# Masked attention over a graph: mask folds spread over a ring of five buffers, plain fp32 products in one group, a one-step lift on GpSimd, two row buffers

**Profiler page.** How to read it: one execution, slowest core, us unless ns; L and a number is a source line. 1 busy time by engine, 2 the same in 40 slices (tenths; PEclk the granted TensorE clock), 3 DMA queues, 4 the chain that set the end, 5 groups by cost and what they waited for, 6 DMA issues and landing times. The chain is left out here.

```text
span 953.4 us, 11134 instructions
## 1 busy us (share of the span) xinstructions
PE 779.8 (82%) x3406; PEld 547.9 (57%) x3406; DVE 699.9 (73%) x944; ACT 560.0 (59%) x856; POOL 383.5 (40%) x437
## 2 busy tenths in 40 slices
PE   5999999999999798979798896666444487998954
PEld 4788888888877686767687653333122243443422
DVE  5999999886557575767689775677989888982602
ACT  5788888787885766666665752233222623556652
POOL 1000000055555544646455731012335634888810
PEclk9999999999999999999999897868767788999977
DMA  8999999968987859686864845574566976999970
GB/s 343 415 417 416 416 416 411 395 233 260 312 281 241 297 190 319 216 290 220 294 217 155 220 132 164 158 212 123 170 188 171 286 204 199 253 291 287 285 206 22
DMA packets 100229, 246.06 MB, mean 258 GB/s; under 512 B 5810, under 2 KB 59220, under 8 KB 83796
## 3 DMA queue, kind: packets, MB, share of 16 engines
q1 hardware_dynamic: 90624, 178.28, 52.3%
q0 software_dynamic: 9216, 67.11, 25.9%
q10 hardware_dynamic: 340, 0.08, 0.0%
HBM read 174.15 MB, written 20.97 MB: 205 GB/s over the span
## 5 line engine op out<-in xcount | busy, mean ns | idle before, releaser
L898 DVE TENSOR_TENSOR adjT_low<-ps,adjT_high 128x512 fp32r<-128x512 f32 x256 | 171.9, 684 | 71.4 <-ACT adjT_high L823 70.5
L409 POOL TENSOR_SCALAR turned<-adjT_high 128x512 f32<-128x512 f32 x128 | 83.7, 654 | 334.6 <-ACT adjT_high L823 318.3
L823 ACT ACTIVATE adjT_high<-ps 128x512 fp32r<-128x512 f32 x256 | 151.2, 599 | 105.3 <-PE ps L620 102.6
L1045 DVE SCALAR_TENSOR_TENSOR nearest<-pens,minus_dst,nearest 128x1024 f32<-128x1024 int8 x96 | 138.6, 1444 | 43.6 <-DMA pens<-mask_dram 39.0
L898 DVE TENSOR_TENSOR split_low<-work,split_high 128x1024 fp32r<-128x1024 f32 x128 | 156.1, 1225 | 18.6 <-ACT split_high L720 7.6
L651 PE MATMUL ps<-late_rows,values 128*128 128x512 f32 x256 | 127.4, 653 | 39.0 <-ACT late_rows L810 32.7
L620 PE MATMUL ps<-ident,work 128*128 128x128 f32 x1024 | 156.6, 277 | 0.0
L720 ACT ACTIVATE split_high<-work 128x1024 fp32r<-128x1024 f32 x128 | 135.4, 1061 | 36.0 <-PE ps L489 28.4
L524 PE MATMUL ps<-adjT_high,split_high 128*128 128x512 f32 x256 | 125.7, 491 | 32.7 <-DVE adjT_low L898 32.6
L620 PEld LDWEIGHTS ps<-ident,work 128*128 128x128 f32 x1024 | 130.0, 143 | 34.0 <-issue 5.3
L810 ACT ACTIVATE late_rows<-late_rows,bias_dst 128x1024 f32<-128x1024 f32 x64 | 70.2, 1139 | 99.8 <-DMA late_rows<-mask_dram 99.8
(11 more groups left out here) (104 smaller groups left out, 966.9 us busy)
## 6 DMA issues: line engine op xcount, KB each, us to landing
work<-in_adj SPq DMA_DIRECT2D x64, 1024.0 KB, 10.6
work<-in_adj SPq DMA_DIRECT2D x32, 2048.0 KB, 8.2
late_rows<-mask_dram POOLq DMA_DIRECT2D x32, 1024.0 KB, 6.9
work<-mask_dram POOLq DMA_DIRECT2D x32, 1024.0 KB, 6.6
mask_dram<-mask SPq DMA_DIRECT2D x64, 256.0 KB, 6.6
pens<-mask_dram SPq DMA_DIRECT2D x64, 256.0 KB, 3.8
x_rows<-in_x SPq DMA_DIRECT2D x32, 64.0 KB, 7.6
x_rows<-in_x SPq DMA_DIRECT2D x8, 256.0 KB, 3.9
```

Source lines behind the costliest of these rows:

```text
L409: nc.gpsimd.tensor_scalar(clipped, adjT_high[:, k % 4, :].bitcast(fp32), TINY, 0.0, ALU.min, ALU.max)\
L823: nc.scalar.activation(adjT_high[:, k % 4, :], ps[:, k % 4, :], ACT.Copy)\
L898: return nc.vector.tensor_tensor(low, whole, high.bitcast(fp32), ALU.subtract)
L1045: taken = nc.vector.scalar_tensor_tensor(rows, pen, here, rows, ALU.add, ALU.min)
```

**Starting point.**

| what | value |
|---|---|
| time, median of 2 runs | 951.17 us (948.95 to 953.4) |
| profiled execution: its time, its span | 955.14 us, 953.4 us |
| TensorE matmul, VectorE, ScalarE, GpSimd busy, share of the span | 82%, 73%, 59%, 40% |
| low parts of stage two (L898, 128x512) | 256, mean 684 ns |
| products of stage two (L524, 128x512) | 3 x 256, mean 400, 403 and 491 ns |
| products of the attention (L651, fp32, 128x512) | 512 records, means 653 and 625 ns |
| folds over chunks 0 to 2 (L1045) | 96, mean 1444 ns; idle before them 43.6 us, 39.0 of it until a mask came from DRAM |
| chain that ended last, largest shares | GpSimd 14%, issue 13%, DMA 4% |

**Computes.**

```python
def _L0_gnn_ref(x, evals, evecs, t):            # evecs is adj
    x_spec = jnp.einsum('nk,nc->kc', evecs, x)
    coefs = jnp.exp(-evals * t_eff)[:, None]
    return jnp.einsum('nk,kc->nc', evecs, coefs * x_spec)

def _L1_gnn_ref(x, adj, W, a):
    Wh = x @ W
    e_src, e_dst = Wh @ a[:d_out], Wh @ a[d_out:]
    e = leaky_relu(e_src[:, None] + e_dst[None, :], 0.2)
    e = jnp.where((adj > 0) | eye, e, NEG_INF)
    return softmax(e, axis=1) @ Wh

x = _layernorm(x + _L0_gnn_ref(x, L0_gnn_evals, adj, L0_gnn_t))
x = _layernorm(x + _L1_gnn_ref(x, adj, L1_gnn_W, L1_gnn_a))
```

**Change tried.** The folds get seven places for masks instead of two: `turned_pens` (three) and `nearest_pens` (two) lie in memory that is free for a part of the time. In stage two a ring of five is used, and 29 pairs are folded there instead of 21. In the last group of stage two the turned tile is kept whole and multiplied once in plain fp32. GpSimd lifts twelve tiles of a chunk instead of ten, by one subtraction, after a Relu on ScalarE (`bend`). Twelve lifts of chunk 0 stand inside the last group instead of eight. The rows that are written out have two buffers.

```diff
-    POOL_TILES = tuple(t for t in range(TILES) if t % 3 == 2)
+    POOL_TILES = tuple(t for t in range(TILES) if t % 5 in (2, 4))
...
-        4: chunk_tasks(0, (4, 5)) + chunk_tasks(1, (0, 1, 2)),
-        5: chunk_tasks(0, (6, 7)) + chunk_tasks(1, (3, 4, 5)),
-        6: chunk_tasks(0, (8, 9)) + chunk_tasks(1, (6, 7, 8)),
-        7: chunk_tasks(0, (10, 11)),
+        4: chunk_tasks(0, (4, 5)) + chunk_tasks(1, range(5)),
+        5: chunk_tasks(1, (5,)) + chunk_tasks(0, (6, 7)) + chunk_tasks(1, (6, 7)),
+        6: chunk_tasks(0, (8, 9)) + chunk_tasks(1, (8, 9)) + chunk_tasks(2, range(4)),
+        7: chunk_tasks(0, (10, 11)) + chunk_tasks(1, (10, 11)) + chunk_tasks(2, (4,)),
     }
     FIRST_TASKS = chunk_tasks(0, range(12, 16))
-    NEXT_TASKS = chunk_tasks(1, range(9, 16))
-    LATE_TASKS = {1: chunk_tasks(2, range(16)) + chunk_tasks(3, range(6)), 2: chunk_tasks(3, range(6, 16))}
+    NEXT_TASKS = chunk_tasks(1, range(12, 16))
+    LATE_TASKS = {1: chunk_tasks(2, range(5, 16)) + chunk_tasks(3, range(5)), 2: chunk_tasks(3, range(5, 16))}
...
+    FOLD_STEPS = {
+        2: (10, 14, 18, 22),
+        3: (10, 14, 18, 22),
+        4: tuple(range(4, 32, 2)),
+        5: tuple(range(8, 28, 2)),
+        6: tuple(range(0, 32, 2)),
+        7: (4, 5, 6, 7, 8, 11, 14, 15, 19, 23),
+    }
...
+    def pen_place(n):
+
+        if n < IN_BACK - len(BACK_TASKS[GROUPS - 1]):
+            return n % 5
+        if n < IN_FIRST:
+            return (0, 1, 4)[n % 3]
+        if n < IN_NEXT:
+            return (0, 1, 5, 6)[n % 4]
+        return (2, 3, 0, 1, 5, 6)[(n - IN_NEXT) % 6]
...
+    def whole(g, k):
+
+        return g == GROUPS - 1
...
             def lift(c, t):
 
-                n = (c - 1) * len(POOL_TILES) + POOL_TILES.index(t)
-                pool.wait_ge(probs_used, (c - 1) * TILES + t + 1)
+                pool.wait_ge(bent, (c - 1) * len(POOL_TILES) + POOL_TILES.index(t) + 1)
                 pool.wait_ge(shift_kept, c)
-                nc.gpsimd.tensor_scalar(score_tile(t), slope_src[:, c * CHUNK:(c + 1) * CHUNK], slope_dst[:, t:t + 1],
-                                        -FAR, ALU.min, ALU.max).then_inc(bent, 1)
-                pool.wait_ge(bent, n + 1)
-                nc.gpsimd.tensor_tensor(halves(score_tile(t)), halves(score_tile(t)), shift_rows[:, c % 2, :, :],
-                                        ALU.add)\
-                    .then_inc(lifted_pool, 1)
+                nc.gpsimd.tensor_tensor(halves(score_tile(t)), base_rows[:, c % 2, :, :], halves(score_tile(t)),
+                                        ALU.subtract).then_inc(lifted_pool, 1)
...
-            EARLY_ADDS = (11, 13, 17, 21)
+            EARLY_ADDS = (11, 15, 19, 23, 27, 31)
...
+                if whole(g, m):
+                    nc.tensor.matmul(ps[:, 4 + g % 2, :], filtered[:, m, :], adjT_whole[:, m % 4, :],
+                                     start=(m == 0), stop=(m == TILES - 1)).then_inc(adjT_used, 1)
+                    return
...
             def centre(turn):
                 act.wait_ge(var_ready, turn + 1)
-                if 0 < turn <= GROUPS:
-                    act.wait_ge(x1_out, turn * 16)
-                if turn > GROUPS:
-                    act.wait_ge(y_out, (turn - GROUPS) * 16)
+                if 1 < turn < GROUPS + 2:
+                    act.wait_ge(x1_out[turn % 2], turn // 2 * 16)
+                if turn >= GROUPS + 2:
+                    act.wait_ge(y_out[turn % 2], (turn - GROUPS) // 2 * 16)
...
+            def bend(c, t):
+
+                act.wait_ge(probs_used, (c - 1) * TILES + t + 1)
+                nc.scalar.activation(score_tile(t), slope_src[:, c * CHUNK:(c + 1) * CHUNK], ACT.Relu,
+                                     bias=steep_dst[:, t:t + 1]).then_inc(bent, 1)
...
-            EARLY_PROBS = (14, 18, 22, 24, 27, 30)
+            EARLY_PROBS = (20, 22, 25, 27, 29, 31)
...
+                    for early in POOL_TILES:
+                        if c + 1 < CHUNKS and t == (max(early + 2, 13 + early // 3) if c == 0 else early + 2):
+                            bend(c + 1, early)
...
-            EARLY_STEPS = (5, 10, 11, 12, 14, 16, 18, 20)
-            NEAR_STEPS = (11, 13, 15, 17, 19, 21, 23, 25, 28, 30)
+            LIFT_STEPS = (9, 10, 12, 13, 17, 18, 20, 21, 25, 26, 28, 29)
...
-                    dve.wait_ge(adjT_high_made, g * TILES + k + 1)
-                    low_part(adjT_low[:, k % 4, :], ps[:, k % 4, :], adjT_high[:, k % 4, :])\
-                        .then_inc(adjT_low_made, 1)
+                    if not whole(g, k):
+                        dve.wait_ge(adjT_high_made, g * TILES + k + 1)
+                        low_part(adjT_low[:, k % 4, :], ps[:, k % 4, :], adjT_high[:, k % 4, :])\
+                            .then_inc(adjT_low_made, 1)
...
-            LATE_STEPS = {1: tuple(range(16)) + tuple(range(22, 28)), 2: tuple(range(10))}
+            LATE_STEPS = {1: tuple(range(0, 32, 2)), 2: tuple(range(0, 22, 2))}
```

More of the change, by code:

```diff
@@ new lines, in build @@
+    LATE_TASKS = {1: chunk_tasks(2, range(5, 16)) + chunk_tasks(3, range(5)), 2: chunk_tasks(3, range(5, 16))}
+    TASKS = [task for g in range(2, GROUPS) for task in BACK_TASKS[g]]         + FIRST_TASKS + NEXT_TASKS + LATE_TASKS[1] + LATE_TASKS[2]
+    FOLD_STEPS = {
[6 more added lines that the diff above has]
+    }
+    IN_BACK = sum(len(BACK_TASKS[g]) for g in range(2, GROUPS))
@@ new lines, in build, with use_of_place, user_before @@
+    IN_FIRST, IN_NEXT = IN_BACK + len(FIRST_TASKS), IN_BACK + len(FIRST_TASKS + NEXT_TASKS)
+    def pen_place(n):
[6 more added lines that the diff above has]
+        return (2, 3, 0, 1, 5, 6)[(n - IN_NEXT) % 6]
+    def use_of_place(n):
+        return sum(pen_place(e) == pen_place(n) for e in range(n + 1))
+    def user_before(n):
+        return max((e for e in range(n) if pen_place(e) == pen_place(n)), default=None)
@@ L100, in taken_after, with lows @@
+    def whole(g, k):
+        return g == GROUPS - 1
+    def lows(g, k):
+        return sum(not whole(h, i) for h in range(g + 1) for i in range(TILES if h < g else k + 1))
     def taken_after(task):
@@ L138, in build @@
         filtered_low = split_low[:, :].rearrange("p (k c) -> p k c", c=C)
-        score_rows = [late_rows[:, 3, :]] + [work[:, s, :] for s in range(SLOTS)] \
-            + [late_rows[:, s, :] for s in range(3)]
+        score_rows = [work[:, s, :] for s in range(SLOTS)] + [late_rows[:, s, :] for s in (3, 0, 1, 2)]
         def score_tile(t):
@@ L154, in build @@
         slope_src = sb("slope_src", [P, N])
+        with ExitStack() as spare:
+            nearest_pens = spare.enter_context(nc.sbuf_tensor("nearest_pens", [P, 2, 2, CHUNK], int8))
         nearest = sb("nearest", [P, N])
         spectrumT = slope_src
-        pens = sb("pens", [P, PENS, 2, CHUNK], int8)
+        pens = sb("pens", [P, 2, 2, CHUNK], int8)
+        pen_places = [pens[:, i, :, :] for i in range(2)] + [turned_pens[:, i, :, :] for i in range(3)] \
+            + [nearest_pens[:, i, :, :] for i in range(2)]
         x_rows = sb("x_rows", [P, G, C])
         sumT = sb("sumT", [P, GW])
-        x1_rows = sb("x1_rows", [P, G, C])
+        x1_rows = sb("x1_rows", [P, 2, G, C])
         x1T = sumT
@@ L244, in build @@
         x1_ready = sem("x1_ready")
-        x1_out = sem("x1_out")
+        x1_out = [sem(f"x1_out{i}") for i in range(2)]
         x1T_psum = sem("x1T_psum")
@@ L252, in build @@
         dst_ready = sem("dst_ready")
-        pens_in = [sem(f"pens_in{i}") for i in range(PENS)]
+        pens_in = [sem(f"pens_in{i}") for i in range(len(pen_places))]
         nearest_set = sem("nearest_set")
@@ L270, in build @@
         rows_taken = sem("rows_taken")
-        y_out = sem("y_out")
+        y_out = [sem(f"y_out{i}") for i in range(2)]
         block = ctx.enter_context(nc.Block())
@@ L314, in load_pens @@
                 c, j = TASKS[n]
-                if n >= PENS:
-                    sp.wait_ge(nearest_taken, 2 * (n - PENS + 1))
-                sp.dma_start(pens[:, n % PENS, :, :], mask_dram[j, c, :, :, :]).then_inc(pens_in[n % PENS], 16)
+                batch = (2 * c + 1) * SLOTS + j // (KP // 2)
+                if n < IN_BACK:
+                    sp.wait_ge(mask_out[batch % MASKS], (batch // MASKS + 1) * 32)
+                if user_before(n) is not None:
+                    sp.wait_ge(nearest_taken, 2 * (user_before(n) + 1))
+                elif pen_place(n) in (2, 3, 4):
+                    sp.wait_ge(setup_done, 1)
+                elif pen_place(n) in (5, 6):
+                    sp.wait_ge(nearest_turned, 2)
+                if n == IN_NEXT:
+                    sp.wait_ge(factor_used, 1)
+                sp.dma_start(pen_places[pen_place(n)], mask_dram[j, c, :, :, :]).then_inc(pens_in[pen_place(n)], 16)
             def load_x(g):
@@ L325, in _ @@
             load_x(0)
+            PENS_LOADED = {
+                2: (2, 0, 0, 0),
+                3: (2, 0, 0, 2),
+                4: (3, 2, 2, 3),
```

(90 more changed lines are left out.)

104 lines of the change are left out of this document (54 added, 50 removed).

**Outcome.** Run time went down by 9.0%.

The changed kernel takes 866.07 us (two runs, 865.85 to 866.29) where the kernel before takes 951.17 us: a ratio of 0.9105, with a 95% interval of 0.9013 to 0.9197, or 85 us less. The forecast was 916 us, in a range of 895 to 938; the direction was right, and the gain was more than twice the forecast one.

The account below looks back on a forecast made before the run. VectorE was taken to bound the first three column chunks of the attention. Folds, lifts, row buffers and stage two's loss gave 951 - 23 - 10 - 11 + 4 = 911 us, raised to 916 for a dependent chain; range 895 to 938.

Parts of the forecast that it names:

- Stage two: Groups 4 to 6: ten more folds cost 13 us, five-place ring recovers much of 39 us mask waiting; 4 us loss in all.
- The plain product: Last group of stage two: 32 low parts (22 us) disappear from VectorE; TensorE pays perhaps 4 us.
- The moved folds: Attention: eight mask pairs, sixteen folds, leave VectorE's queue for stage two, about 23 us less.
- The lifts: Attention: eight lifts leave VectorE's queue, four to GpSimd in chunks 1 and 2, four into the last group; 10 us.
- The row buffers: At the end, ScalarE waited 14.3 us for a row buffer to be written out; two buffers remove about 11.
- The discount of 5 us for a dependent chain: Attention: part of the gain is lost to the chain from one chunk to the next, so 916 instead of 911.
- The rival that was named: Denser folds delay low parts in groups 4 to 6, plain products stretch the last group, bends block exponentials: 960; slower 0.04.

**Why the prediction was wrong.**

The main cause of the outcome is masks that come in time in stage two. With three more places for them and loads issued up to a group ahead, and nothing else changed, the kernel before took 924.97 instead of 952.41 us, 27.4 us less, the largest part of the 85 us that any run isolated. Before, the folds of groups 4 to 6 waited 24.8 us for masks: 16.7 of it at the first fold of each group, whose mask was issued only after the group's first eight tiles. VectorE works in order, so the low parts stood behind the waiting folds, TensorE waited 17.5 us for them, and its granted clock fell to 0.50 after such a wait and averaged 0.93 in these groups, against 1.00 with the earlier loads.

Point by point:

- **Stage two was the step that failed.** The prediction said that the ring of five places "should take back much of the 39 us" of waiting for masks, and then entered stage two with a loss of 4 us, as if the waits were slack that the ten added folds would fill; it does not ask who stood behind a waiting fold. Measured, groups 4 to 7 became 23.5 us shorter: 27.7 from the waits and the clock, minus 8.1 for ten more folds (13 were forecast), and 3.9 from the last group. Of the 39 us, 24.8 stood in groups 4 to 6; the 11.7 us in groups 2 and 3, whose masks are still issued in the group that folds them, did not go away (13.8 us in the changed kernel).
- **The plain product was put in as a cost of 4 us on TensorE; it was a gain.** With the split products put back the kernel took 872.58 us, 6.5 more. The low parts left, 22 us of VectorE, as the prediction said, but with them VectorE was the limit of that group (52.63 of 54 us busy), and leaving them out gained until TensorE became the limit (45.93 of 46.6 us). The other six of the sixteen moved folds and four lifts also went into this group; the prediction gave them no price there, and the group still became 3.9 us shorter than before.
- **The moved folds were right.** The prediction gave 23 us of VectorE's work for sixteen folds in the attention. With the folds given out as before, chunks 0 to 2 were 26.7 us longer, 20.0 of it VectorE's busy time and the rest time in which it stood, most of all 6.8 us in one wait for a mask; that run also has most folds of chunk 1 in a row, so these 6.7 us are not the folds' alone. The whole kernel took 882.59 us, after what stage two gave back 16.5 more. Chunk 1 shows the limit: VectorE was busy for 105.4 of 117 us in it before, and for 87.5 of 90 us after.
- **The lifts: the sum was about right, where they count was not.** The prediction had 10 us for eight lifts as VectorE's work, four of them in chunks 1 and 2, and said that those of chunk 3 do not count. With the old two-step lift of ten tiles put back the kernel took 869.36 us, 3.3 more; chunks 0 to 2 changed by 0.7 us, and chunk 3 took 3.9 us more. With the old opening of chunk 0 (eight lifts in the last group instead of twelve, and the last rows later on each engine) the kernel took 874.92 us, 8.9 more; chunk 0 was 9.2 us longer, 6.0 of it VectorE's work (the four lifts were put at 5), and 3.2 its idle time, which was not in the sum.
- **The row buffers were right.** Forecast 11 us; with a single buffer's wait put back the kernel took 878.55 us, 12.5 more.
- **The discount of 5 us for a dependent chain was not seen.** The five undone parts make 16.5 + 3.3 + 6.5 + 12.5 + 8.9 = 47.7 us, and with 27.4 for the masks of stage two 75 of the 85 us: the whole is more than the parts measured alone. The open part lies in the attention: chunks 0 to 2 became 53.0 us shorter (33 were forecast for folds and lifts), of which the folds, the opening and the lift make 36.6 (26.7, 9.2 and 0.7). With the folds given out as before chunk 2 took 65.2 us, still 14.4 less than in the kernel before. What no run took back by itself is the larger number of places in the attention and the new order of folds and lifts there; which of them it is, or whether several parts are needed at once, stays open.
- **The rival that was named** (denser folds delay the low parts, plain products stretch the last group, the Relu on ScalarE blocks the exponentials) was seen in its first part only, as the 8.1 us for ten folds, 3.1 of which were one more wait for a mask.

**What to carry to other kernels.**

When an engine that works in order waits for a DMA in the middle of its queue, look at who waits behind it before calling the wait slack: here a side task whose loads were issued late held up the products of the main task, and TensorE lost clock as well. Buffers help by the time at which they let a load be issued: where the masks were issued in the group before, into five places, two groups with ten folds each took 39.0 us and one 42.2, against 38.7 us for a group that has none; where they were still issued in the same group, the folds waited as before. So side work belongs where the other engine is the limit, and how far ahead its loads are issued decides whether it is free there. And if work is taken from the limiting engine, the gain ends where the next one becomes the limit: 22 us off VectorE in the last group shortened it by 7.4.

**What the runs showed of the hardware.**

**Folds with both operands in SBUF are slowed when GpSimd lifts; folds that accumulate in PSUM are not.** The same fold has two forms. Duration of one, minimum, median and maximum in ns, first of the form in SBUF, in chunk 1 of the kernel before and in the attention of the changed one, then of the form that accumulates in PSUM, in each:

```profile
L1045 DVE SCALAR_TENSOR_TENSOR nearest<-pens,minus_dst,nearest x28: 1274/1284/3150, 665.9 to 728.4; 128x1024 f32<-128x1024 int8 x28
```

```profile
L1127 DVE SCALAR_TENSOR_TENSOR nearest<-turned_pens,minus_dst,nearest x12: 1249/1284/3320, 540.0 to 655.6; 128x1024 f32<-128x1024 int8 x12
```

```profile
L1052 DVE SCALAR_TENSOR_TENSOR ps<-pens,minus_dst,ps x30: 1254/1287/1292, 741.3 to 809.7; 128x1024 f32<-128x1024 int8 x30
```

```profile
L1134 DVE SCALAR_TENSOR_TENSOR ps<-turned_pens,minus_dst,ps x12: 1271/1287/1291, 682.5 to 747.1; 128x1024 f32<-128x1024 int8 x12
```

The medians agree, but the form in SBUF has cases of over 3 us, and no fold in PSUM took over 1.29 us; the folds in SBUF that GpSimd's work overlapped by less than a twentieth took at most 1.29 us, in both kernels. The Trainium skill, page "SBUF — State Buffer", section "Who interferes with whom", says that a VectorE instruction with two inputs in SBUF contends with a GpSimd instruction that reads SBUF. By that rule, the trace agrees: only the form with two SBUF inputs is slowed. Not every fold that a lift meets is slowed: in the changed kernel a lift overlaps 14 folds of this form, of which nine take 1.75 to 3.55 us and five, overlapped for 0.22 to 0.42 of their time, at most 1.29 us. It is not why the moved folds were worth 26.7 us in the attention: the folds in SBUF there took 84.0 us for 54 with the folds given out as before and 63.7 us for 38, 1.27 us for each of the sixteen. No run took GpSimd's lifts away.

**TensorE's clock fell after waits of some us.** In the kernel before it did 0.80 us of work between 374 and 379 us, and was granted 0.50 between 379 and 385 us; with five places for masks and earlier loads the clock was 1.00 throughout groups 4 to 6. The Trainium skill, page "TensorE: Matmul & The Clock Gate", section "HAM oscillation — how this bites in real kernels", describes such waits for a DMA, after which the products start at the lower clock; the trace agrees, with a wait that reached TensorE through VectorE.
